# Last dense stage of a graph network: bias matmuls grouped over two tiles, two of eight heads gated by ScalarE, groups of four tiles, unrolled

## The diff under test

The stage now works in 97 full groups of 4 tiles of 128 nodes and one group of 4 tiles of 84 nodes (392 tiles), written out without a loop. TensorE takes tiles in pairs: heads, heads, bias, bias of the first tile, then bias, bias, heads, heads of the second. ScalarE applies Relu to six heads in one instruction (768 columns) and takes each of the last two heads with an instruction of its own, whose scale is the node's gate, into a separate buffer. VectorE multiplies and adds the six heads as before and then adds each of the two gated heads with one instruction over the four tiles (512 columns). Rows have five slots in place of three, intermediate buffers two in place of three, and the output is stored from SyncE's queue, three groups behind its loads.

```diff
+LT = 4
+LSLOTS = 5
+ZB = 3
+LOWH, HIGHH = slice(0, 4), slice(4, 8)
+DIRECT = 2
+def last_groups(K):
+    full, rest = divmod(K.N, LT * D)
+    assert rest % LT == 0
+    return [(c * LT * D, D) for c in range(full)] + ([(full * LT * D, rest // LT)] if rest else [])
+def last_rows(dram, at, q):
+    return dram[at:at + q * LT, :].rearrange("(p t) d -> p t d", t=LT)
 def dense_last(nc, K):
-    ZB = DSLOTS
-    names = ["s_tp", "s_ct", "s_mx", "s_exp", "s_x3"]
-    with phase(nc, "last", names, ["ld", "st", "comb", "zdone", "zread"], DSLOTS) as (block, s):
-        row = [s.sb(f"row{u}", [D, GT, ROW]) for u in range(DSLOTS)]
-        res = [s.sb(f"res{u}", [D, GT, D]) for u in range(DSLOTS)]
-        at_ = [s.sb(f"at{u}", [D, GT, D]) for u in range(DSLOTS)]
-        z = [s.sb(f"z{u}", [D, GT, HEADS, D]) for u in range(DSLOTS)]
-        gate = [s.sb(f"gate{u}", [D, GT, HEADS]) for u in range(DSLOTS)]
-        sm, rs = s.sb("sm", [D, GT]), s.sb("rs", [D, GT])
-        ps_t = s.ps("t", [D, 8, D])
+    groups = last_groups(K)
+    NG = len(groups)
+    CHAIN = HEADS - DIRECT
+    names = ["s_tp", "s_ct", "s_mx", "s_exp", "s_gate", "s_z", "s_relu", "s_gated", "s_x3", "s_fin"]
+    with phase(nc, "last", names, ["ld", "st"], LSLOTS) as (block, s):
+        row = [s.sb(f"row{u}", [D, LT, ROW]) for u in range(LSLOTS)]
+        res = [s.sb(f"res{u}", [D, LT, D]) for u in range(LSLOTS)]
+        at_ = [s.sb(f"at{u}", [D, LT, D]) for u in range(2)]
+        zc = [s.sb(f"zc{u}", [D, LT, CHAIN, D]) for u in range(2)]
+        zg = [s.sb(f"zg{u}", [D, DIRECT, LT, D]) for u in range(2)]
+        gate = [s.sb(f"gate{u}", [D, LT, HEADS]) for u in range(3)]
+        sm, rs = s.sb("sm", [D, LT]), s.sb("rs", [D, LT])
+        ps_t = s.ps("t", [D, LT, D])
         ps_z = [s.ps(f"z{n}", [D, HEADS, D]) for n in range(ZB)]
-        def tile(c, w, t):
-            j = w * GT + t
-            return j % ZB, uses(K, c, w) * (DSLOTS * GT // ZB) + j // ZB
         @block.sync
         def _(sp):
-            def body(n, u, stage):
-                if g := stage(0):
-                    c, w, q, at = g
-                    if again_step(n):
-                        sp.wait_ge(s.s_x3, c - DSLOTS + 1)
-                        hold(sp, s)
-                    sp.dma_start(row[w][0:q], node_rows(K.rows, q, at)).then_inc(s.ld[w], 16)
-            steps(sp, K, 0, body)
-        @block.gpsimd
-        def _(gp):
-            def body(n, u, stage):
-                if g := stage(2):
-                    c, w, q, at = g
-                    gp.wait_ge(s.comb[w], uses(K, c, w) + 1)
-                    hold(gp, s)
-                    gp.dma_start(node_rows(K.out, q, at), res[w][0:q]).then_inc(s.st[w], 16)
-            steps(gp, K, 2, body)
-            for u in range(DSLOTS):
-                gp.wait_ge(s.st[u], 16 * (K.NGI + (1 if K.REM and u == 0 else 0)))
+            for n in range(NG + 3):
+                if n < NG:
+                    c, w, (at, q) = n, n % LSLOTS, groups[n]
+                    if c >= LSLOTS:
+                        sp.wait_ge(s.s_x3, c - LSLOTS + 1)
+                    sp.dma_start(row[w][0:q], last_rows(K.rows, at, q)).then_inc(s.ld[w], 16)
+                if n >= 3:
+                    c, w, (at, q) = n - 3, (n - 3) % LSLOTS, groups[n - 3]
+                    sp.wait_ge(s.s_fin, c + 1)
+                    sp.dma_start(last_rows(K.out, at, q), res[w][0:q]).then_inc(s.st[w], 16)
+            for u in range(LSLOTS):
+                sp.wait_ge(s.st[u], 16 * len(range(u, NG, LSLOTS)))
         @block.tensor
         def _(pe):
-            def body(n, u, stage):
-                if g := stage(0):
-                    c, w, q, at = g
-                    pe.wait_ge(s.ld[w], uses(K, c, w) * 16 + 16)
-                    pe.wait_ge(s.s_ct, c)
-                    for t in range(GT):
+            def bias(b, q, hs, start):
+                return nc.tensor.matmul(ps_z[b][0:q, hs, :], K.onesb[0:3, 0:q], K.b3s[:, hs, :], start=start, stop=not start)
+            def heads(b, c, t, q, hs, start):
+                return nc.tensor.matmul(ps_z[b][0:q, hs, :], at_[c % 2][:, t, 0:q], K.w3[:, hs, :], start=start, stop=not start)
+            def free(j):
+                if j >= ZB:
+                    pe.wait_ge(s.s_relu, j - ZB + 1)
+                    pe.wait_ge(s.s_gated, DIRECT * (j - ZB + 1))
+            def pair(c, t, q):
+                j = c * LT + t
+                b0, b1 = j % ZB, (j + 1) % ZB
+                free(j)
+                heads(b0, c, t, q, LOWH, True)
+                heads(b0, c, t, q, HIGHH, True)
+                bias(b0, q, LOWH, False)
+                bias(b0, q, HIGHH, False).then_inc(s.s_z, 1)
+                free(j + 1)
+                bias(b1, q, LOWH, True)
+                bias(b1, q, HIGHH, True)
+                heads(b1, c, t + 1, q, LOWH, False)
+                heads(b1, c, t + 1, q, HIGHH, False).then_inc(s.s_z, 1)
+            for n in range(NG + 1):
+                if n < NG:
+                    c, w, (at, q) = n, n % LSLOTS, groups[n]
+                    pe.wait_ge(s.ld[w], 16 * (c // LSLOTS) + 16)
+                    if c:
+                        pe.wait_ge(s.s_ct, c)
+                    for t in range(LT):
                         last = nc.tensor.transpose(ps_t[:, t, 0:q], row[w][0:q, t, D:2 * D], K.ident[0:q, 0:q])
                     last.then_inc(s.s_tp, 1)
-                if g := stage(1):
-                    c, w, q, at = g
-                    pe.wait_ge(s.s_ct, c + 1)
-                    for t in range(GT):
-                        b, before = tile(c, w, t)
-                        pe.wait_ge(s.zread[b], before)
-                        for half in (0, 1):
-                            hs = slice(half * 4, half * 4 + 4)
-                            nc.tensor.matmul(ps_z[b][0:q, hs, :], at_[w][:, t, 0:q], K.w3[:, hs, :], start=True, stop=False)
-                            last = nc.tensor.matmul(ps_z[b][0:q, hs, :], K.onesb[0:3, 0:q], K.b3s[:, hs, :],
-                                                    start=False, stop=True)
-                        last.then_inc(s.zdone[b], 1)
-            steps(pe, K, 1, body)
+                if n >= 1:
+                    pe.wait_ge(s.s_ct, n)
+                    pair(n - 1, 0, groups[n - 1][1])
+                    pair(n - 1, 2, groups[n - 1][1])
         @block.scalar
         def _(act):
-            def body(n, u, stage):
-                if g := stage(0):
-                    c, w, q, at = g
+            for n in range(NG + 1):
+                if n < NG:
+                    c, (at, q) = n, groups[n]
                     act.wait_ge(s.s_tp, c + 1)
-                    nc.scalar.copy(at_[w][:, :, 0:q], ps_t[:, 0:GT, 0:q]).then_inc(s.s_ct, 1)
+                    if c >= 2:
+                        act.wait_ge(s.s_z, LT * (c - 1))
+                    nc.scalar.copy(at_[c % 2][:, :, 0:q], ps_t[:, :, 0:q]).then_inc(s.s_ct, 1)
                     act.wait_ge(s.s_mx, c + 1)
-                    nc.scalar.activation(gate[w][0:q], gate[w][0:q], ACT.Exp).then_inc(s.s_exp, 1)
-                if g := stage(1):
-                    c, w, q, at = g
-                    act.wait_ge(s.comb[w], uses(K, c, w))
-                    for t in range(GT):
-                        b, before = tile(c, w, t)
-                        act.wait_ge(s.zdone[b], before + 1)
-                        nc.scalar.activation(z[w][0:q, t], ps_z[b][0:q], ACT.Relu).then_inc(s.zread[b], 1)
-            steps(act, K, 1, body)
+                    nc.scalar.activation(gate[c % 3][0:q], gate[c % 3][0:q], ACT.Exp).then_inc(s.s_exp, 1)
+                if n >= 1:
+                    c, (at, q) = n - 1, groups[n - 1]
+                    if c >= 2:
+                        act.wait_ge(s.s_fin, c - 1)
+                    for t in range(LT):
+                        j = c * LT + t
+                        act.wait_ge(s.s_z, j + 1)
+                        nc.scalar.activation(zc[c % 2][0:q, t], ps_z[j % ZB][0:q, 0:CHAIN, :], ACT.Relu).then_inc(s.s_relu, 1)
+                        act.wait_ge(s.s_gate, c + 1)
+                        for k in range(DIRECT):
+                            nc.scalar.activation(zg[c % 2][0:q, k, t, :], ps_z[j % ZB][0:q, CHAIN + k, :], ACT.Relu,
+                                                 scale=gate[c % 3][0:q, t, CHAIN + k:CHAIN + k + 1]).then_inc(s.s_gated, 1)
         @block.vector
         def _(v):
-            def body(n, u, stage):
-                if g := stage(0):
-                    c, w, q, at = g
+            for n in range(NG + 2):
+                if n < NG:
+                    c, w, (at, q) = n, n % LSLOTS, groups[n]
                     lg = row[w][0:q, :, 2 * D:ROW]
-                    v.wait_ge(s.ld[w], uses(K, c, w) * 16 + 16)
+                    v.wait_ge(s.ld[w], 16 * (c // LSLOTS) + 16)
                     nc.vector.tensor_reduce(out=sm[0:q], in_=lg, axis=mybir.AxisListType.X, op=ALU.max)
```

(40 more changed lines are left out.)

## The computation

```python
coeff = softmax(logits, axis=-1)             # logits = h @ W_dict + b_dict, made earlier
total = 0
for k in range(8):
    total += relu(a @ W[k] + b[k]) * coeff[:, k:k + 1]   # W[k] is 128 x 128
return x + total
```

## Where the time went without the edit

| | |
|---|---|
| median of 3 runs | 5776.49 us (5775.02 to 5787.75) |
| profiled execution, its own time | 5791.19 us |
| its span in the profile | 5789.6 us |
| TensorE busy, whole span | 3257.7 us (56%) |
| VectorE busy, whole span | 3969.6 us (69%) |
| head matmuls of the last stage (L1941) | 881.6 us, x1580 |
| bias matmuls of the last stage (L1942) | 304.2 us, x790 |
| multiply-adds of the last stage (L1996), the 7 heads after the first | 775.1 us, x2765 |
| Relu of the last stage (L1964) | 404.8 us, x395 |
| busy in a stretch of 100 us inside the stage (5000 to 5100) | TensorE 100.00, VectorE 85.40, ScalarE 41.24, GpSimd 3.78 |
| granted clock of TensorE in that stretch | 1.00 |

### Its profile

How to read it: one execution, slowest core, us unless ns; L and a number is a source line. 1 busy time by engine, 2 the same in 40 slices (tenths; PEclk the granted TensorE clock), 3 DMA queues, 4 the chain that set the end, 5 groups by cost and what they waited for, 6 DMA issues and landing times. The chain is left out here.

```text
span 5789.6 us, 64167 instructions
## 1 busy us (share of the span) xinstructions
PE 3257.7 (56%) x11069; PEld 1827.7 (32%) x11069; DVE 3969.6 (69%) x13588; ACT 2258.6 (39%) x4509; POOL 2594.8 (45%) x2150
## 2 busy tenths in 40 slices
PE   4764444444437647758221443332322299999998
PEld 1224443434414424424111442222222223333332
DVE  6988888888837676778545554434544378888888
ACT  2335555555537744425254121001323234444443
POOL 3546665666526625344231536777888700000000
PEclk9985555555557768879555555555555599999999
DMA  2002222222223312222464873334333222222221
GB/s 98 0 20 58 75 67 73 67 67 74 67 59 84 86 43 57 49 41 58 95 168 117 200 173 68 75 76 87 75 80 81 74 71 73 69 69 69 72 71 47
DMA packets 646979, 442.23 MB, mean 76 GB/s; under 512 B 279420, under 2 KB 588775, under 8 KB 646491
## 3 DMA queue, kind: packets, MB, share of 16 engines
q1 hardware_dynamic: 367097, 248.63, 15.1%
q0 software_dynamic: 134272, 121.82, 10.5%
q10 hardware_dynamic: 145475, 70.43, 4.6%
HBM read 233.73 MB, written 210.61 MB: 77 GB/s over the span
## 5 line engine op out<-in xcount | busy, mean ns | idle before, releaser
L1941 PE MATMUL last_ps_z<-k_w,last_at 128*128 128x512 f32 (+1 forms) x1580 | 881.6, 640 | 0.0
L1996 DVE SCALAR_TENSOR_TENSOR last_res<-last_z,last_gate,last_res 128x128 f32<-128x128 f32 x2765 | 775.1, 346 | 47.9 <-issue 5.6
L1964 ACT ACTIVATE last_z<-last_ps_z 128x1024 f32<-128x1024 f32 (+1 forms) x395 | 404.8, 1025 | 664.2 <-PE last_ps_z L1942 664.2
L1916 POOL DMA_DIRECT2D out<-last_res x79 | 42.7, 541 | 1109.1 <-DVEq L1999 1109.1
L743 POOL DMA_INDIRECT gat_g<-gat_out,gat_rec x200 | 252.6, 1263 | 405.5 <-DMA gat_rec<-records_d 322.6
L1848 PE MATMUL first_ps_t<-k_ident,first_row 128*128 128x128 f32 (+1 forms) x395 | 104.3, 429 | 490.7 <-ACTq L1805 490.7
L743 POOL DMA_INDIRECT gat_g<-in_x,gat_rec x200 | 259.8, 1299 | 230.7 <-issue 208.6
L1942 PE MATMUL last_ps_z<-k_b3s,k_onesb 3*128 3x512 bf16 (+1 forms) x790 | 304.2, 385 | 0.0
L1357 POOL DMA_INDIRECT hop_g<-hop,hop_rec x200 | 253.4, 1267 | 90.6 <-issue 58.5
L398 POOL DMA_INDIRECT first_recinf<-node_info,first_recidx x200 | 256.2, 1281 | 68.8 <-issue 68.5
L1941 PEld LDWEIGHTS last_ps_z<-k_w,last_at 128*128 128x128 f32 (+1 forms) x1580 | 233.8, 187 | 161.5 <-issue 161.5
(11 more groups left out here) (377 smaller groups left out, 9563.2 us busy)
## 6 DMA issues: line engine op xcount, KB each, us to landing
node_rows<-first_row SPq DMA_DIRECT2D x78, 660.0 KB
last_row<-node_rows SPq DMA_DIRECT2D x78, 660.0 KB
first_x<-in_x SPq DMA_DIRECT2D x78, 320.0 KB
out<-last_res POOLq DMA_DIRECT2D x78, 320.0 KB
gat_out<-gat_orow SPq DMA_DIRECT2D x75, 224.0 KB
hop<-hop_orow ACTq DMA_DIRECT2D x50, 224.0 KB
gat_rec<-records_d SPq DMA_DIRECT2D x75, 84.0 KB
rank_keyb_src<-in_src SPq DMA_DIRECT2D x1, 6250.0 KB, 18.0
```

The source lines that it names most:

```text
L1941: nc.tensor.matmul(ps_z[b][0:q, hs, :], at_[w][:, t, 0:q], K.w3[:, hs, :], start=True, stop=False)
L1964: nc.scalar.activation(z[w][0:q, t], ps_z[b][0:q], ACT.Relu).then_inc(s.zread[b], 1)
L1996: nc.vector.scalar_tensor_tensor(out=res[w][0:q, t, :], in0=z[w][0:q, t, k, :], scalar=gate[w][0:q, t, k:k + 1], in1=before, op0=ALU.mult, ...
```

## On the chip

The kernel now needs 2.2% less time.

The kernel takes 5654.34 us (median of 4 runs, 5649.72 to 5657.71) against 5778.86 us (4 runs) for the kernel before, measured beside it: a ratio of 0.9782, 95% interval 0.9765 to 0.9799, 124.5 us less. The profiled execution took 5652.19 us, its span is 5650.5 us.

A forecast was written before the change was run, and what follows sets the result against it. VectorE was to bound the last stage: multiply-adds 7.2, softmax 1.5 and wide adds 1.5 us, 10.2 to 10.3 a group, about 1,005 for 98 groups. Losing 115 to 120 us plus some tail gave 5656 us, range 5610 to 5695.

The forecast's parts named there:

- The bound before: Last stage before the change: TensorE alone sets the time, 14.3 us per five tiles, about 1,125 us for 79 groups.
- TensorE's order: Last stage, head and bias matmuls: a pair of tiles takes 4.6 us instead of 5.5, four tiles with transposes 9.7 us.
- A later bias: Last stage, TensorE: each of three biases in a pair after the first takes an estimated 0.22 us.
- the change of type: Last stage, TensorE: one switch to bfloat16 and back is left in a pair of tiles where there were four.
- The new bound: Last stage after the change: VectorE sets the end at 10.2 to 10.3 us a group, about 1,005 us for 98 groups.
- The wide add: Last stage, VectorE: an add of 512 columns takes about 0.65 to 0.7 us, two with drains 1.5 us.
- ScalarE: Last stage: Relus, gated heads at most 0.48 us each, copy and exponential total 8 us a group, off the path.
- The sum: Whole last stage: it loses about 115 to 120 us, with a few more from a shorter tail.
- the tail: End of the last stage: a shorter tail saves a few us more.
- Slower through ScalarE holding the buffers: Last stage: ScalarE holds PSUM buffers, a group takes over 11.5 us; at 12, about 5825 us; any slower time 0.05.

## Afterwards

### Why the prediction was right

5656 us was forecast, with 5610 to 5695 as the range, and 5654.34 was measured. The main cause of the gain is that both engines near the limit were relieved together. TensorE alone held a tile of the kernel before for 2.85 us (14.23 us for five); with the biases grouped it needs 2.41, and with two heads moved to ScalarE VectorE needs 2.59 (10.36 us for four) and sets the pace. Over 392 tiles that is about 100 of the stage's 120.9 us.

- **The bound before.** Read was a stage of TensorE alone, 14.3 us for five tiles and about 1,125 us for 79 groups, with VectorE about 1 us behind. The stage took 1150.2 us, which is 79 times 14.23, 1,124, and 26 for filling and emptying. (79 times 14.3 would be 1,130; the total that was written down is the one that came true.)
- **TensorE's order.** Forecast was that only one change from float32 to bfloat16 and back is left of four in a pair of tiles, and 9.7 us for four tiles. With VectorE's load cut so far that TensorE was the bound, a group took 9.63 us. A later bias was put at 0.22 us and takes 0.216. With each bias put back behind its heads, and all else kept, a group took 11.38 us and the kernel lost nearly its whole gain (ratio 0.9966 to the kernel before, against 0.9782). The time of the new order is right, but the cause that the forecast named, the change of type, is not borne out. A bias also differs from a head matmul in its rows, the entries that are multiplied and summed for one output: 3 against 128. In one other stage of this kernel the type changes and costs nothing, and in another the rows alone change and it costs the same (the last section has both). Grouping removes both changes at once, so the forecast could not suffer from this.
- **The new bound.** Forecast was that VectorE takes over at 10.2 to 10.3 us: six heads in 7.2, softmax 1.5, two wide adds 1.5. A typical group takes 10.31, 7.32 and 1.41 and 1.58 in the timeline, and the chain runs through VectorE. Leaving out the bias matmuls altogether changed nothing (stage 1027.9 us against 1029.3), and taking all eight heads back to VectorE made a group 11.20 us and the stage 93.1 us longer. The mean of 10.36, with a pause of about 0.4 us in one group of seven, was not forecast.
- **The wide add.** Estimated at 0.65 to 0.7 us from one of twice the columns, it took 0.693. "VectorE: DVE Perf Modes" of the Trainium skill (the section on the TRN2 errata) gives (N+151)/0.96 ns for a float32 add of two tensors, an estimate of 691 ns for 512 columns; the trace agrees.
- **ScalarE.** This term was an upper bound and too high: at most 0.48 us for a gated head, from an activation with both a bias and a scale for each partition, and 8 us for a group. A gated head took 0.383 us, and with TensorE as the bound ScalarE was busy for 61% of 9.63 us, 5.9. It was off the path either way, so it cost the forecast nothing. "ScalarE: Activation LUTs" of the Trainium skill (section "What ACT_TABLE_LOAD costs") states 186 ns plus 0.833 ns a column with immediates and about 93 more for each per-partition operand. That is an estimate of 386 ns for a gated head with one such operand and 479 with two; the traces have 383 and 480.
- **The sum.** Forecast were 115 to 120 us and a few more from the tail; the group totals behind it, about 1,125 less 1,005, are 120. The groups gave 79 times 14.23 less 98 times 10.36, 109 us, and filling and emptying went from 26 to 14 us: 120.9 together. The groups were put 11 us too high and the ends too low by about as much. That the two errors cancel, and the forecast came within 2 us, is luck.
- **Slower through ScalarE holding the buffers.** A group of over 11.5 us because ScalarE keeps the PSUM buffers was named as the strongest way to a slower kernel, with 0.05 for any slower time. It did not come. TensorE waits for a buffer about 0.5 us a group, but behind VectorE's pace.

The parts do not add. Against the kernel before, the stage shortened by 18.9 us with ScalarE's gating alone (1131.3 us) and by 27.8 with the grouping alone (1122.4), but by 120.9 with both. In the kernel before TensorE needed 2.85 us for a tile and VectorE (14.23 less 1.0 of waiting, over five tiles) 2.65. Whoever relieves one meets the other. With groups of four, where softmax and the drains are spread over fewer tiles, VectorE without ScalarE's help needed 11.27/4 = 2.82. The unrolling, the size of the groups, the store from SyncE's queue and the other numbers of slots were in both experiments and were not tried alone; with the biases behind their heads a tile took 11.38/4 = 2.85 us, as before, so in the steady state they gave TensorE nothing. That kernel's 18.9 us are about what three tiles fewer, 8.5 us, and ends of 16 us in place of 26 make. Which of the four changes shortens the ends stays open.

### What to carry to other kernels

Read the second bound before costing a relief of the first: the gain is the smaller of what the relief removes and the distance to the next engine, here 0.03 us of a tile's time (2.85 to 2.82) out of the 0.44 that the grouping frees on TensorE (2.85 to 9.63/4 = 2.41), until VectorE is relieved too. Write down each engine's need for one period, as a sum of pitches between starts from the chain (not of mean durations, which overlap), and take the largest. Matmuls of 3 or 32 rows that alternate with matmuls of 128 rows cost a toll at each change; when both accumulate into the same banks in any order, put those of one kind together across neighbouring tiles. Before the cause of a toll is named, look for another place in the trace where only one of its possible causes is present. Whether a bias padded with rows of zeros to 128 would pay no toll at all was not tried.

### What the runs showed of the hardware that was not expected

- The toll of changing between heads and biases was the same wherever it stood, in the pieces of the chain: a bias alone behind float32 heads 0.32 us against 0.216 inside a run of biases, heads between biases 1.05 to 1.06 against 0.86 behind float32, so 0.30 us for a round trip. Transposes in float32 show it too: four took 0.44 us behind heads and 0.59 behind a bias.
- A change of type alone costs nothing. An early stage of the kernel before alternates float32 matmuls of 98 rows with bfloat16 ones of 125 rows, 512 columns each (granted clock 1.00 in 140 to 160 us; the rows are the first number behind the names, as 98 in 98*125):

```profile
147.94 1.12 PE L223 MATMUL rank_ps_look_src<-k_cnt_src,rank_ohpt_src 98*125 98x512 f32 x2 [1.89 <-DVE rank_junk_src L286]
148.89 0.38 PE L225 MATMUL rank_ps_count_src<-rank_ohc_src,rank_ohp_src 125*98 125x512 bf16 x1
149.11 1.02 PE L223 MATMUL rank_ps_look_dst<-k_cnt_dst,rank_ohpt_dst 98*125 98x512 f32 x2
149.97 0.38 PE L225 MATMUL rank_ps_count_dst<-rank_ohc_dst,rank_ohp_dst 125*98 125x512 bf16 x1
```

From start to start the bfloat16 matmul takes 0.22 us and the float32 one behind it 0.86, as in an unbroken run of either.
- A change of the number of rows alone costs the toll. A stage in the middle has float32 matmuls only, of 500 columns, where one of 32 rows follows one of 128 (granted clock 1.00 in 2225 to 2245 us):

```profile
2235.93 1.00 PE L804 MATMUL gat_ps_e<-k_hd,k_wr 128*128 128x500 f32 x2
2236.86 1.10 PE L805 MATMUL gat_ps_e<-gat_eat,k_we 32*128 32x500 f32 x2
2237.89 0.37 PE L811 MATMUL gat_ps_r<-k_ident,gat_rwide 125*128 125x125 f32 x1
```

They take 0.93 and 1.03 us from start to start, where two instructions behind a matmul of the same rows are 0.42 us each by their single starts, 0.84. The extra 0.09 and 0.19 add up to 0.28, nearly the 0.30 above. 98 and 125 rows next to each other cost nothing, 128 next to 3 or to 32 do; where between these the toll begins, and why, was not tried.
- TensorE's granted clock rose and fell where the engine had short idle pieces, and did not follow the busy time: in the kernel without the biases it was 1.00 in 5300 to 5400 us, at 74.63 us busy, and 0.91 in 5200 to 5300, at 82.49, as the same matmuls take longer at the lower of the two levels (1.2 and 2.4 GHz). Its mean was 0.96 over 5000 to 5400 us. All this had no effect on the time, since VectorE set it.
